# The w product of every sixth tile on GpSimd, the other five on VectorE in operations of three and two tiles

## The diff under test

VectorE's w operation covers three tiles for even groups and two for odd ones (`nt = 3 - g % 2`). The third tile of the odd groups, tile 5 of each channel, is made by GpSimd in a new function `g_w`, which it runs after its m product of tile 1 of the same channel. A new semaphore `wp` counts these products: the scan of tile 5 waits for it, and so do the reload of dt and du and the rewriting of bcl.

```diff
@@ q_rep (loads of dt and du) @@
             q.wait_ge(s["w"], 2 * (dd - 1))
+            q.wait_ge(s["wp"], dd - 1)
...
@@ a_front @@
                     a.wait_ge(s["w"], 128 * (c - 1))
+                    a.wait_ge(s["wp"], DH * (c - 1))
...
@@ v_w @@
+        nt = 3 - g % 2
         v.tensor_tensor(
-            out=sl(wb, (g % 2) * 3072, 3072).rearrange("p (a b) -> p a b", a=3),
-            in0=AP(dur, (dd % 2) * TN, [[2 * TN, 128], [0, 3], [1, TN]]),
-            in1=sl(bcl, ((c % 2) * 12 + t3) * TN, 3072).rearrange(
-                "p (a b) -> p a b", a=3),
+            out=sl(wb, (g % 2) * 3072, nt * TN).rearrange(
+                "p (a b) -> p a b", a=nt),
+            in0=AP(dur, (dd % 2) * TN, [[2 * TN, 128], [0, nt], [1, TN]]),
+            in1=sl(bcl, ((c % 2) * 12 + t3) * TN, nt * TN).rearrange(
+                "p (a b) -> p a b", a=nt),
             op=ALU.mult).then_inc(s["w"], 1)
@@ v_scan @@
+        if j % NT == 5:
+            v.wait_ge(s["wp"], J // NT + 1)
...
+    def g_w(g, c, dd):
+        g.wait_ge(s["rdu%d" % (dd % 2)], 16 * (dd // 2 + 1))
+        g.tensor_tensor(out=sl(wb, 3072 + 2 * TN, TN),
+                        in0=sl(dur, (dd % 2) * TN, TN),
+                        in1=sl(bcl, ((c % 2) * 12 + 5) * TN, TN),
+                        op=ALU.mult).then_inc(s["wp"], 1)
...
@@ gpsimd_program @@
             for j in range(NJ):
                 g_m(g, c, j)
+                if j % NT == 1:
+                    g_w(g, c, c * DH + j // NT)
```

## What the kernel has to compute

```python
dt = softplus(einsum('blhr,dr->blhd', dt_x, dt_proj_w) + dt_proj_b)
A = -exp(A_log)
def step(h, inp):
    dt_t, b_t, c_t, u_t = inp
    a_bar = exp(dt_t[..., None] * A[None, :, None, :])
    h = a_bar * h + (dt_t * u_t)[..., None] * b_t[:, :, None, :]
    y_t = einsum('bhds,bhs->bhd', h, c_t)
    return h, y_t
...
x1 = residual + y @ out_proj_w.T + out_proj_b
h2 = rmsnorm(x1)
s = x1 + silu(h2 @ gate_w.T) * (h2 @ up_w.T) @ down_w.T
out = x + s * silu(quantized(xn) @ quantized(weight).T * scales + bias)
```

## Where the time went without the edit

| | |
|---|---|
| time, median of three | 5,961.57 us |
| profiled execution, its own time | 5,959.92 us |
| its span (slowest core) | 5,958.4 us |
| VectorE (DVE) busy | 5,125.7 us, 86% |
| GpSimd (POOL) busy | 3,429.9 us, 58% |
| TensorE (PE) busy | 3,038.1 us, 51% |
| ScalarE (ACT) busy | 2,767.8 us, 46% |
| scans (L1143) | 2 x 768, 3,462.5 us |
| w products (L1126) | 512, 964.7 us, mean 1,884 ns |
| m products (L1249) | 1,536, 3,287.2 us, mean 2,143 ns |
| chain that ended last | DVE 42%, issue 19%, PE 13%, ACT 11% |

### Profiler output for the unedited kernel

How to read it: one execution, slowest core, us unless ns; L and a number is a source line. 1 busy time by engine, 2 the same in 40 slices (tenths; PEclk the granted TensorE clock), 3 DMA queues, 4 the chain that set the end, 5 groups by cost and what they waited for, 6 DMA issues and landing times.

```text
span 5958.4 us, 50339 instructions; the slowest of 8 cores (5922.2 to 5958.4 us)
## 1 busy us (share of the span) xinstructions
PE 3038.1 (51%) x9743; PEld 1088.3 (18%) x9936; DVE 5125.7 (86%) x3161; ACT 2767.8 (46%) x4009; POOL 3429.9 (58%) x1660
## 2 busy tenths in 40 slices
PE   2443353533356556354546556444446656533388
PEld 1211111200012122121112212111112212100033
DVE  1269988899899999999989999999979999999733
ACT  4546565544433333656544444656643343334321
POOL 2036665677666656657556666666645666677600
PEclk9665665755577777566777866576677666555588
DMA  7544556421244344343344444344344344212244
GB/s 109 101 124 88 94 119 84 120 60 47 51 104 99 111 101 110 77 105 83 83 118 96 124 97 113 79 95 92 80 115 97 101 113 104 74 47 51 64 159 149
DMA packets 300015, 571.96 MB, mean 96 GB/s; under 512 B 59520, under 2 KB 116992, under 8 KB 299072
## 3 DMA queue, kind: packets, MB, share of 16 engines
q1 hardware_dynamic: 298432, 551.96, 38.0%
q0 software_dynamic: 1280, 16.78, 2.8%
HBM read 502.57 MB, written 99.63 MB: 101 GB/s over the span
## 4 chain that ended last, share of the span: by engine, by line
DVE 42%; issue 19%; PE 13%; ACT 11%; DMA 9%; POOL 3%; SPq 1%; DVEq 1%; ACTq 0%; POOLq 0%
DVE hb L1143 32%; DVE wb L1126 7%; ACT pa L906 4%; PE pg L615 4%; PE pg L602 4%; POOL mb L1249 3%; DMA dur<-g_du 2%; DMA wst<-g_op 2%; DMA g_xn<-fa 2%; PE pg L556 1%; PE pg L626 1%; DMA g_du<-ba 1%; PE pg L543 1%; DMA wst<-g_pw 1%; DMA wst<-g_bcw 1%
## 5 line engine op out<-in xcount | busy, mean ns | idle before, releaser
L1249 POOL TENSOR_TENSOR mb<-hb,bcl 128x1024 bf16<-128x1024 f32 x1536 | 3287.2, 2143 | 2166.4 <-DVE wb L1126 1709.7
L906 ACT ACTIVATE pa<-dtr,cols 128x1024 f32<-128x1024 f32 x1536 | 1714.6, 1117 | 2483.7 <-DVE hb L1143 2456.1
L639 PE MATMUL py<-mb,sel 128*128 128x512 bf16 x3005 | 1209.8, 517 | 1716.2 <-POOL mb L1249 1432.6
L1143 DVE TENSOR_TENSOR_SCAN hb<-pa,cy,wb 128x1024 f32<-128x1024 f32 x768 | 1755.7, 2329 | 0.7 <-DVE wb L1126 0.4
L1143 DVE TENSOR_TENSOR_SCAN hb<-pa,wb 128x1024 f32<-128x1024 f32 x768 | 1706.8, 2268 | 7.2 <-ACT cy L912 4.4
L1126 DVE TENSOR_TENSOR wb<-dur,bcl 128x3072 bf16<-128x3072 bf16 x512 | 964.7, 1884 | 91.6 <-DMA dur<-g_du 91.5
L639 PEld LDWEIGHTS py<-mb,sel 128*128 128x128 bf16 x3072 | 287.4, 110 | 2537.4 <-issue 2469.9
L602 PE MATMUL pg<-ba,wst 128*128 128x512 bf16 x2007 | 617.6, 473 | 210.3 <-DVE fa L1078 196.1
L615 PE MATMUL pg<-ba,wst 128*128 128x512 bf16 x1005 | 322.8, 490 | 159.8 <-DVE fa L1092 152.3
L556 PE MATMUL pg<-ba,wst 128*128 128x512 bf16 x1251 | 334.8, 418 | 128.3 <-ACT fa L852 68.6
L602 PEld LDWEIGHTS pg<-ba,wst 128*128 128x128 bf16 x2048 | 232.5, 116 | 593.4 <-issue 538.0
(11 more groups left out here) (95 smaller groups left out, 2280.3 us busy)
## 6 DMA issues: line engine op xcount, KB each, us to landing
dtr<-g_dt SPq DMA_DIRECT2D x256, 512.0 KB
dur<-g_du SPq DMA_DIRECT2D x256, 256.0 KB
wst<-g_gu SPq DMA_DIRECT2D x128, 512.0 KB, 9.2
wst<-g_dn SPq DMA_DIRECT2D x64, 512.0 KB, 3.7
wst<-g_bcw SPq DMA_DIRECT2D x96, 256.0 KB, 4.3
fa<-x SPq DMA_DIRECT2D x32, 512.0 KB, 8.2
g_xn<-fa SPq DMA_DIRECT2D x32, 512.0 KB, 14.7
wst<-g_pw SPq DMA_DIRECT2D x64, 256.0 KB, 8.8
```

The lines of the kernel that those rows point to most:

```text
L639: i = t.matmul(out=sl(py, hf * 512, 512), lhsT=sl(sel, d8 * 128, 128), rhs=sl(mb, (J % 4) * TN + hf * 512, 512), start=first, stop=last, s ...
L906: a.activation(out=sl(pa, (J % 2) * TN, TN), in_=sl(dtr, (dd % 2) * TN, TN), func=AF.Exp, scale=col(C_A + ti)).then_inc(s["exp"], 1)
L1143: v.tensor_tensor_scan(out=sl(hb, (J % 3) * TN, TN), data0=sl(pa, (J % 2) * TN, TN), data1=sl(wb, (g % 2) * 3072 + (j % 3) * TN, TN), init ...
L1249: g.tensor_tensor(out=sl(mb, (J % 4) * TN, TN), in0=sl(hb, (J % 3) * TN, TN), in1=sl(bcl, ((c % 2) * 12 + 6 + ti) * TN, TN), op=ALU.mult). ...
```

## Timing with the edit

The edit cost 1.3% of the run time.

The changed kernel takes 6,039.65 us (median of four runs, 6,036.34 to 6,051.05) against 5,961.48 us before: a ratio of 1.0131, 95% interval 1.0113 to 1.015. It is slower by 78 us, 1.3%, clear of the noise though under 2%. It was forecast slower by 218 us.

What follows compares the result with a forecast made beforehand. The prediction took VectorE to bound the scan stages, with GpSimd hardly freer. Quiet periods' 190 us, down-projection's some 35 us and a break-even rest summed to +225 us, slightly rounded down: 6,180 us, range 6,030 to 6,310.

Steps and rivals of the forecast that it cites:

- VectorE's relief: Scan stages: one tile in six leaves VectorE's w, saving about 0.6 us per six tiles, 157 us over 256 periods.
- GpSimd's product takes about 2 us: GpSimd's added w product, once per six tiles, was estimated at 2 us from an m product's 2.17 us.
- The third m ends about 8.6 us after its group began: First group: VectorE's three-tile w, wanted at 6.64 us, is held some 1.9 us; net +1.3 us per quiet period.
- the second group keeps its old balance: In the second three-tile group of each six-tile period, VectorE and GpSimd were expected to stay balanced as before.
- 55 to 60% of the periods are quiet: Guess by the stages' tile counts, of 256 six-tile periods without VectorE background work: 145 x 1.3 = 190 us lost.
- The down-projection stages lose some 35 us: Stages with down-projection as background work were expected to lose about as much each as quiet ones, some 35 us.
- the rest breaks even: The remaining periods, neither quiet nor in down-projection stages, were expected to gain or lose about nothing.

## Afterwards

### Why the direction was right and the size wrong

The main cause of the 78 us: VectorE's w (the products dt u times b that the scans read) and GpSimd's products (m, scan results times c, and since the change the w of every sixth tile) do not run side by side, and the seventh product per six tiles used up the time in which they kept out of each other's way. The cut of w from six tiles to five saved VectorE nothing: w went from 964.7 to 973.9 us busy, because it was held. At the 1.73 and 1.20 us of an unheld w, an estimate, 79 us of w before and 224 us after are holding, and background operations that read two SBUF tensors took 58 us more. With w replaced by operations of the same lengths that read one tensor in place of two, and all seven products in place, no such operation was held and the kernel took 5,830.26 us, 1.7% less than the kernel before (5,933.14 us, timed beside it) in place of 1.3% more. So it is the holding that costs, and in quiet periods (six tiles without background work on VectorE) GpSimd's seventh product costs nothing by itself: such a period took 15.87 us in that run and 16.12 with the shorter w and no seventh product. Background operations were still held there, so that run does not show the seventh product to be free everywhere.

That matches the Trainium skill, page "SBUF — State Buffer", section "Who interferes with whom": a VectorE instruction with two SBUF inputs contends with a GpSimd instruction that reads SBUF, and issue order decides who blocks. This case's trace agrees where one is clearly ahead: with w 0.09 us ahead, w took 1.74 us and the m products behind it 1.5 us more than their own length; with GpSimd's product 0.43 us ahead, the product took 2.11 us and w 3.29. Closer starts it does not settle: of 402 products that started less than 0.06 us ahead of a w, 395 were the ones held, and no run here tells whether their starts in the profile show the order of issue.

The steps of the prediction, one by one:

- *VectorE's relief is 0.6 us per period, 157 us over 256 periods, all on the path.* Nearly right in a quiet period (16.65 to 16.12 us), too much in all: the shorter w operations without the seventh product gave 107 us (76 to 138).
- *GpSimd's product takes about 2 us.* Right: 2,136 ns in the mean.
- *The third m ends about 8.6 us after its group began, and the three-tile w, wanted at 6.64 us, is held until then, +1.3 us per quiet period.* The collision came, but in 79 of 93 quiet periods with the roles exchanged: w started 0.09 us ahead, the m was held 1.5 us, and the bill came with the next, two-tile w, which took 2.78 us in place of some 1.3. That the second group keeps its old balance was therefore wrong. The usual quiet period went from 16.65 to 17.54 us, +0.9 us; the mean over all quiet ones was +0.82 us. Where the collision came as forecast, the three-tile w alone held (5 of 93), the period grew by 1.5 us.
- *55 to 60% of the periods are quiet, 145 x 1.3 = 190 us.* This is the term that failed, the largest of the sum, and both its factors were too high by about the same share. The count was guessed from tables of due tiles: the trace has 93 of 252 per core, 37%. The price was that of the collision with the roles the other way. As measured, 93 x 0.82 = 77 us (68 without four periods that now wait for a load).
- *The down-projection stages lose some 35 us, the rest breaks even.* The former lost 17.7 us, and all periods with background work together came out even. That was right in sum only: the convolution lost 14.4 us too, and the other stages gained what these two lost.

So the mechanism, mutual exclusion, and with it the direction were forecast for the right reason; the size was not. By this count the loss is 77 - 10 = 67 us in the mean of the cores. From the first to the last scan the cores grew by 45 to 78 us, 67 in the mean; the 78 us of the measured time compare one slowest core with another (core 0 before, core 6 after).

### What to carry to other kernels

Before work is moved from VectorE to GpSimd, look for what already keeps the two apart: here GpSimd idled 1,709.7 us in a written wait for w, and that was not free time but the slot in which w ran undisturbed. Price the moved operation together with what it pushes into the other engine's two-input SBUF operations, and count in the trace how many periods are as tight as the one you price. If an engine's busy time rises after work was taken from it, suspect that it is being held; compare mean and shortest duration of one operation to see it (here 1,805 and some 1,200 ns).

### What the runs showed of the hardware

- Holding is nearly whole, not shared: an m that started 0.09 us after a w lost about 1.5 us, and a w that started 0.43 us after a GpSimd product lost 1.55 of the 1.68 us for which that still ran (3.29 against 1.74).
- Nearly all that was held on VectorE read two SBUF tensors; the exception is eight tensor_scalar operations with one (753 ns in the mean before, 865 after). A product of one SBUF and one PSUM operand stayed at 0.69 us beside GpSimd's products, and the scans, which read one operand from PSUM and write 1,024 columns, took 2.26 to 2.35 us throughout.
- Maxima over bf16 columns of one SBUF tensor ran unhindered beside products on GpSimd (1.73 and 1.19 us, never over 1.756), and in that quiet period the products kept 2.12 us.
- By the starts in the profile, a w that began up to 0.06 us after a GpSimd product mostly ran at its own length while the product was held (395 of 402).
- A waiting operation is not always next: in the kernel without the written wait a w lasted 6.00 us while GpSimd ended one product and made two more; in the changed kernel the longest w on the slowest core was 4.27 us, and an m lasted 7.71 us while VectorE ran six convolution operations and a w. What decides the turn was not settled.
